# Attention outputs and the next row's x transposed by DMA instead of by TensorE

## The diff under test

The units `ot` of all rows and `xt` of rows 1 to 3 are gone, with their loads into `tok` and their copies out of PSUM; row 0's `xt`, whose tiles are still in SBUF, stay on TensorE. In their place SyncE issues DMA transposes from DRAM: one of 128 tokens x 1024 into `oT` for each tile of the output projection (`outs`, 64 of 256 KB, 4 buffers instead of 2), and one of 512 tokens x 1024 into `xn_T` for each quarter of the next row (`xt`, 12 of 1 MB, after the last v projection of the row). `oT` lies on memory that the feed-forward's `h_sb` also uses, so `outs` waits for the row's last f2, and the planner places an o four steps after it. In the order of one step's loads, `outs` and `xt` come behind the weights and the bias `bo`. The first projections of the next row start four steps into the last pair of heads.

```diff
+OTSLOTS = 4
-COST = {..., "ot": 2, "gt": 2, "xt": 2, "fl": 0, "p7": 1, "o7": 1}
+COST = {..., "gt": 2, "xt": 2, "fl": 0, "p7": 1, "o7": 1}
...
 def first_projections(r):
-    units = [("xt", r, t) for t in range(16)]
-    return units + [(w, r, 0, n) for n in range(4) for w in ("q", "k", "v")]
+    return [(w, r, 0, n) for n in range(4) for w in ("q", "k", "v")]
...
 def out_projection(r, tiles):
-    tiles = list(tiles)
-    units = [("ot", r, tiles[0])]
-    for i, mt in enumerate(tiles):
-        if i + 1 < len(tiles):
-            units.append(("ot", r, tiles[i + 1]))
-        units += [("o", r, mt, 0), ("o", r, mt, 1)]
-    return units
+    return [("o", r, mt, n) for mt in tiles for n in range(2)]
...
-        if kind in ("ot", "o"):
-            return self.rows_stored(r, unit[2]) + (5 if r == self.R - 1 else 3)
+        if kind == "o":
+            return max(self.rows_stored(r, unit[2]) + (6 if r == self.R - 1 else 4), self.step["f2", r, 1, 7, 3] + 4)
...
-            whole = 12 * 8 + (32 if l // 32 == 7 else 0)
+            whole = 12 * 8
...
-                free = bool(part) and (late or not (part[0][0] == "xt" and self.has(g, "xt")))
+                free = bool(part) and (l // 32 < 7 or l % 32 >= 4)
...
+        for n, (_, r, mt, _) in enumerate(self.out_tiles):
+            s = max(self.rows_stored(r, mt) + 1, step["f2", r, 1, 7, 3])
+            if n >= OTSLOTS:
+                s = max(s, step[("o",) + self.out_tiles[n - OTSLOTS][1:3] + (1,)])
+            put(sp, s, "outs", n)
+        for r in range(1, R):
+            for n in range(4):
+                put(sp, max(step["v", r - 1, PAIRS - 1, 3], self.ln_step(r, 4 * n + 3) + 5), "xt", r, n)
...
-                "tok": 0, "w1": 1, "w2": 1, "wq": 1, "bv": 1, "wo": 1, "bo": 1, "x": 2, ...
+                "outs": 2, "xt": 2, "w1": 1, "w2": 1, "wq": 1, "bv": 1, "wo": 1, "bo": 1, "x": 2, ...
...
-        oT = es.enter_context(nc.sbuf_tensor("oT", [128, 2, DT, 128], BF16))
+        oT = es.enter_context(nc.sbuf_tensor("oT", [128, OTSLOTS, DT, 128], BF16))
...
-            if kind == "tok":
...
-                eng.dma_start(out=tok[:, n % TOKSLOTS, :], in_=src[u[2] * 128:(u[2] + 1) * 128, :]).then_inc(*TOK[n % TOKSLOTS].up(n, 16))
+            if kind == "outs":
+                n = t[1]
+                _, r, mt, _ = plan.out_tiles[n]
+                eng.wait_ge(*OSTG[mt // 4 % 2].at(plan.rows_stored(r, mt) // STEPS - 1))
+                eng.wait_ge(*FILL.at(("f2", r, 1, 7, 3)))
+                if n >= OTSLOTS:
+                    eng.wait_ge(*FILL.at(("o",) + plan.out_tiles[n - OTSLOTS][1:3] + (1,)))
+                eng.dma_start_transpose(out=oT[:, n % OTSLOTS], in_=od[r % 2][mt * 128:(mt + 1) * 128, :]).then_inc(*OUTS[n % OTSLOTS].up(n, 16))
+            elif kind == "xt":
+                r, n = t[1], t[2]
+                eng.wait_ge(*FILL.at(("v", r - 1, PAIRS - 1, 3)))
+                for k in range(2):
+                    eng.wait_ge(*XNST[k].at((r, 4 * n + 2 + k)))
+                eng.dma_start_transpose(out=xn_T[:, :, n * 512:(n + 1) * 512], in_=xnd[r % 2][n * 512:(n + 1) * 512, :]).then_inc(*XTL[n].up(r, 16))
...
                 if n == 0:
                     eng.wait_ge(*WOL.at(r))
-                    eng.wait_ge(*ACT.at(("oT", r, mt)))
+                    eng.wait_ge(*OUTS[at % OTSLOTS].at(at))
...
-            elif u[0] == "ot":
-                _, r, mt = u
-                turn = plan.turn[u]
-                eng.activation(oT[:, mt % 2], ps_t[plan.bank[turn]][:, :, :], AF.Identity)._wait_ge(*FILL.at(u)).then_inc(*ACT.up(("out of bank", turn)))
...
-            elif kind == "xt":
-                _, r, t = u
-                v(eng.tensor_copy(xn_T[:, :, t * 128:(t + 1) * 128], ps_t[plan.bank[turn]][:, :, :]), out)
```

More of the change, by code:

```diff
@@ L50 @@
 TOKSLOTS = 3
+OTSLOTS = 4
 WQSLOTS = 4
 RING = 4
-COST = {"q": 8, "k": 8, "v": 8, "o": 8, "f1": 8, "f2": 8, "ot": 2, "gt": 2, "xt": 2, "fl": 0, "p7": 1, "o7": 1}
+COST = {"q": 8, "k": 8, "v": 8, "o": 8, "f1": 8, "f2": 8, "gt": 2, "xt": 2, "fl": 0, "p7": 1, "o7": 1}
 def row_projections(r, p):
@@ L190, in place_row @@
                     queue = stream
-                elif free and part[0][0] == "xt":
-                    queue = part
                 elif inside or able and hurry:
@@ L234, in banks @@
                 held = None
-        self.token_tiles = [u for u in self.order if u[0] in ("ot", "gt", "xt")]
+        self.token_tiles = [u for u in self.order if u[0] == "gt"]
+        self.out_tiles = [u for u in self.order if u[0] == "o" and u[3] == 0]
+        self.out_index = {u[1:3]: n for n, u in enumerate(self.out_tiles)}
         self.token_index = {u: n for n, u in enumerate(self.token_tiles)}
@@ L259, in loads @@
         for n, u in enumerate(self.token_tiles):
[L260 to L268, removed]
+            s = step[self.token_tiles[n - TOKSLOTS]] if n >= TOKSLOTS else 0
+            put(pool, max(s, self.rank_step(u[1], 15) + 7), "gather", n)
+        for n, (_, r, mt, _) in enumerate(self.out_tiles):
[6 more added lines that the diff above has]
+                put(sp, max(step["v", r - 1, PAIRS - 1, 3], self.ln_step(r, 4 * n + 3) + 5), "xt", r, n)
         for r in range(R):
@@ L346, in loads @@
         rank = {"pow": 0, "gather": 1, "scatter": 1, "oadd": 2, "oadd7": 3, "comb": 3, "cvw1": 4, "cvwq": 4, "cvw2": 4, "cvwo": 4, "base": 5,
-                "tok": 0, "w1": 1, "w2": 1, "wq": 1, "bv": 1, "wo": 1, "bo": 1, "x": 2, "ostage": 3, "scst": 2, "scld": 2, "combld": 2, "xnst": 4, "basest": 4}
+                "outs": 2, "xt": 2, "w1": 1, "w2": 1, "wq": 1, "bv": 1, "wo": 1, "bo": 1, "x": 2, "ostage": 3, "scst": 2, "scld": 2, "combld": 2, "xnst": 4, "basest": 4}
         for tasks in sp + pool:
@@ L425, in _write_program @@
     BASE0, XN0 = signals("BASE0", 2), signal("XN0")
-    TOK, GATH = signals("TOK", TOKSLOTS), signals("GATH", TOKSLOTS)
+    GATH, OUTS, XTL = signals("GATH", TOKSLOTS), signals("OUTS", OTSLOTS), signals("XTL", 4)
     WQ0, WQL, BVL = signals("WQ0", WQSLOTS), signals("WQL", WQSLOTS), signals("BVL", 2)
@@ L550, in emptied @@
         u = plan.turns[turn]
-        if u[0] == "ot" or u[0] == "xt" and u[1] == 0:
+        if u[0] == "xt":
             return ACT.at(("out of bank", turn))
@@ L639, in task @@
                 if r > 1 and p == 0 and c < 2:
-                    eng.wait_ge(*FILL.at(("ot", r - 2, ST - 1)))
+                    eng.wait_ge(*OUTS[plan.out_index[r - 2, ST - 1] % OTSLOTS].at(plan.out_index[r - 2, ST - 1]))
                 eng.dma_start(out=od[r % 2, c * 512:(c + 1) * 512, p * 128:(p + 1) * 128].rearrange("(q p) d -> p q d", p=128), in_=ostg[:, b % 2]).then_inc(*OSTG[b % 2].up(b, 16))
@@ L721, in task @@
                 eng.wait_ge(*VEC.at(("index", r)))
-                eng.wait_ge(*FILL.at(plan.token_tiles[n - TOKSLOTS]))
+                if n >= TOKSLOTS:
+                    eng.wait_ge(*FILL.at(plan.token_tiles[n - TOKSLOTS]))
                 if r == 0:
@@ L797, in bank_free, with x_there @@
                 eng.wait_ge(*emptied(plan.follows[plan.turn[u]]))
+        def x_there(r, n):
+            if r == 0:
+                eng.wait_ge(*ACT.at(("xnT", 0, 4 * n + 3)))
+            else:
+                eng.wait_ge(*XTL[n].at(r))
         def unit(u):
@@ L809, in unit @@
                 if p == 0:
-                    eng.wait_ge(*(ACT if r == 0 else VEC).at(("xnT", r, 4 * n + 3)))
+                    x_there(r, n)
                 if n == 0:
@@ L825, in unit @@
                         mm = eng.matmul(bank[:, i * 128:(i + 1) * 128], xn_T[:, k, kt * 128:(kt + 1) * 128], wq_sb[:, w % WQSLOTS, k, :], start=(k == 0), stop=(k == DT - 1))
[L826 to L830, removed]
-                else:
-                    eng.wait_ge(*(GATH if kind == "gt" else TOK)[n % TOKSLOTS].at(n))
+            elif kind in ("xt", "gt"):
+                if kind == "xt":
+                    eng.wait_ge(*ACT.at(("xn0", u[2])))
+                    src = xn0[:, u[2], :]
+                else:
+                    n = plan.token_index[u]
+                    eng.wait_ge(*GATH[n % TOKSLOTS].at(n))
                     src = tok[:, n % TOKSLOTS, :]
@@ L851, in unit @@
                 _, r, mt, n = u
+                at = plan.out_index[r, mt]
                 if n == 0:
                     eng.wait_ge(*WOL.at(r))
-                    eng.wait_ge(*ACT.at(("oT", r, mt)))
+                    eng.wait_ge(*OUTS[at % OTSLOTS].at(at))
                 heads = heads_of(u)
                 for k in range(heads):
-                    mm = eng.matmul(bank[:, :], oT[:, mt % 2, k, :], wo_sb[:, k, n * 512:(n + 1) * 512], start=(k == 0), stop=(k == heads - 1))
+                    mm = eng.matmul(bank[:, :], oT[:, at % OTSLOTS, k, :], wo_sb[:, k, n * 512:(n + 1) * 512], start=(k == 0), stop=(k == heads - 1))
             elif kind == "f1":
@@ L961, in unit @@
                 gelu(u[1], u[2], 32 + u[3])
-            elif u[0] == "ot":
-                _, r, mt = u
```

(11 more changed lines are left out.)

## What the kernel has to compute

```python
# x: (32, 2048, 1024) f32; D = 1024, 16 heads of 64, F = 4096
xn = layernorm(x)
q, k, v = (heads(xn @ w.T + b) for w, b in ((wq, bq), (wk, bk), (wv, bv)))
attn = softmax(q @ k.T / 8)                     # per head, 2048 x 2048
a = merge(attn @ v) @ wo.T + bo                 # the output projection

scores = xn @ w_router                          # one per token
top, idx = top_k(scores, S // 2)                # 1024 tokens of the 2048
sel = take(xn, idx)
f = xn + scatter_add(idx, sigmoid(top) * (gelu(sel @ W1 + b1) @ W2 + b2))
return x + a + f
```

## Baseline

| | |
|---|---|
| time, median of 3 | 3314.48 us |
| the profiled execution | 3315.09 us |
| its span, slowest core | 3313.2 us |
| TensorE busy (matmul) | 3097.8 us, 93% |
| ScalarE busy | 2328.7 us, 70% |
| VectorE busy | 1678.0 us, 51% |
| chain that ended last | TensorE 80%, VectorE 8%, DMA 5%, ScalarE 4%, issue 3% |
| data by the queue of SyncE's DMAs | 306.14 MB, 29.8% of the 16 engines' span |

### Its profile

One profiled execution on the slowest core, in us unless ns is written; L12 is line 12 of the kernel. 1 busy time (PEld: TensorE's weight loads), 2 busy tenths in 40 slices (PEclk: granted clock), 3 DMA queues, 4 the chain that ended last, 5 costly groups with the idle time before them and its releaser, 6 DMA issues.

```text
span 3313.2 us, 95986 instructions; the slowest of 8 cores (3285.1 to 3313.2 us)
## 1 busy us (share of the span) xinstructions
PE 3097.8 (93%) x39184; PEld 1960.4 (59%) x39184; DVE 1678.0 (51%) x3076; ACT 2328.7 (70%) x2672; POOL 373.3 (11%) x377
## 2 busy tenths in 40 slices
PE   5778899999999999999999999998999999999987
PEld 3444476558655567656755557754865546756753
DVE  5666633772365773572256684376236464155122
ACT  5667665876676886786667786687667687688664
POOL 1331000100122000100022100010002200000011
PEclk9889899999999999999999999999999999999998
DMA  8689846533455344432355543352345432242257
GB/s 216 172 142 182 156 135 147 147 115 119 108 105 142 113 125 126 132 110 85 113 126 95 167 126 105 129 133 93 111 117 105 98 102 72 80 109 74 71 109 134
DMA packets 205651, 401.49 MB, mean 121 GB/s; under 512 B 90800, under 2 KB 94960, under 8 KB 195056
## 3 DMA queue, kind: packets, MB, share of 16 engines
q1 hardware_dynamic: 183328, 306.14, 29.8%
q0 software_dynamic: 21904, 89.21, 17.6%
HBM read 300.02 MB, written 146.64 MB: 135 GB/s over the span
## 4 chain that ended last, share of the span: by engine, by line
PE 80%; DVE 8%; DMA 5%; ACT 4%; issue 3%; POOL 0%; SPq 0%; POOLq 0%; DVEq 0%; ACTq 0%
PE ps_f L876 14%; PE ps_s L891 14%; PE ps_v L907 13%; PE ps_f L814 12%; PE ps_f L865 11%; PE ps_f L825 7%; PE ps_f L857 6%; ACT attn L937 3%; DMA xst<-x 2%; PE ps_t L836 2%; DVE gs L1124 1%; DVE gy L1134 1%; DVE bn L1018 1%; DVE h_sb L1119 1%; DMA tok<-xnd,idxu 1%
## 5 line engine op out<-in xcount | busy, mean ns | idle before, releaser
L937 ACT ACTIVATE attn<-ps_s 128x1024 bf16<-128x1024 f32 x2048 | 1981.0, 1025 | 863.3 <-PE ps_s L891 841.0
L907 PEld LDWEIGHTS ps_v<-v_sb,attn 128*128 128x128 bf16 x16384 | 624.1, 98 | 218.8 <-issue 97.9
L907 PE MATMUL ps_v<-v_sb,attn 128*128 128x65 bf16 x16384 | 676.9, 194 | 60.2 <-DVE ostg L1210 40.9
L891 PE MATMUL ps_s<-q_sb,k_sb 64*128 64x512 bf16 x4096 | 641.1, 385 | 45.1 <-ACT attn L937 36.1
L876 PEld LDWEIGHTS ps_f<-w_sb,h_sb 128*128 128x128 bf16 x8192 | 459.8, 98 | 84.3 <-issue 84.0
L876 PE MATMUL ps_f<-w_sb,h_sb 128*128 128x128 bf16 x8192 | 499.2, 219 | 0.5 <-issue 0.4
L865 PE MATMUL ps_f<-xng_T,w_sb 128*128 128x512 bf16 x2048 | 489.0, 383 | 5.3 <-DVE gy L1134 3.7
L814 PE MATMUL ps_f<-xn_T,wq_sb 128*128 128x512 bf16 x1984 | 477.0, 384 | 12.2 <-DVE q_sb L1160 10.9
L865 PEld LDWEIGHTS ps_f<-xng_T,w_sb 128*128 128x128 bf16 x2048 | 182.4, 98 | 292.5 <-issue 108.5
L814 PEld LDWEIGHTS ps_f<-xn_T,wq_sb 128*128 128x128 bf16 x1984 | 175.4, 98 | 291.5 <-issue 117.5
L1134 DVE TENSOR_SCALAR gy<-ps_f,hb 128x512 f32<-128x512 f32 x256 | 192.3, 751 | 169.6 <-PE ps_f L865 165.3
(11 more groups left out here) (97 smaller groups left out, 1740.1 us busy)
## 6 DMA issues: line engine op xcount, KB each, us to landing
w_sb<-w1d SPq DMA_DIRECT2D x256, 256.0 KB, 2.8
w_sb<-w2d SPq DMA_DIRECT2D x64, 1024.0 KB, 5.1
out<-ost POOLq DMA_DIRECT2D x64, 512.0 KB
xst<-x SPq DMA_DIRECT2D x48, 512.0 KB, 5.1
out<-xst SPq DMA_DIRECT2D x48, 512.0 KB, 4.5
wq_sb<-wqkvd SPq DMA_DIRECT2D x92, 256.0 KB, 3.5
tok<-od SPq DMA_DIRECT2D x64, 256.0 KB
od<-ostg SPq DMA_DIRECT2D x126, 128.0 KB
```

Of the source, the lines that this page charges most:

```text
L891: mm = eng.matmul(ps_s[i][:, par * 512:(par + 1) * 512], k_sb[64 * par:64 * par + 64, p % 2, kt * 128:(kt + 1) * 128], q_sb[64 * par:64 * ...
L907: mm = eng.matmul(ps_v[:, par, q * 65:(q + 1) * 65], attn[:, g % 2, i, par, q * 128:(q + 1) * 128], v_sb[:, p % 2, kt, par, 0:65], start=( ...
L937: eng.activation(attn[:, g % 2, i].rearrange("p a q -> p (a q)"), ps_s[i][:, :], AF.Exp, scale=0.125)._wait_ge(*SCORE.at((g, i))).then_inc ...
```

## Forecast, written ahead of the run

TensorE, busy for 93% of the span, was taken to set the pace. About 81 us off (70 of transposes, 5.1 and 6.1 of waits) and 15 added gave 3314 - 81 + 15, about 3250 us, range 3205 to 3325.

## Measured

About level: a run takes 0.4% more time than it did.

The changed kernel is slightly slower: 1.004 of the kernel before (95% interval 1.003 to 1.005), with medians of 3329.32 us against 3315.76 us over 22 executions each.

The account below looks back on a forecast made before the run.

Parts of the forecast that it names:

- 11 of waits taken off: On TensorE's own path: 5.1 us of waits for loaded attention-output tiles and 6.1 us for their copies out of PSUM go.
- About 15 us for the last row and late first tiles: At the output projection: about 15 us added for waits; the chain already showed 11.75 us in the last row.
- The work taken off TensorE, about 70 us: On TensorE: 112 units of 8 transposes go, 896/1152 of the group's 90.0 us, about 70 us.
- SyncE's queue, amid the f2 phase, as the way to a slower kernel: In f2: four 1 MB transposes delay the next w2 slab some 70 us, three rows ending near 3440 us; "a real chance".
- A plain load's time as a measure of the transposing one: On SyncE's queue: at the plain rate, 5.1 us per 1 MB, a row's four transposes need about 20 us, costing little.
- the rival's four times: On SyncE's queue: each 1 MB transpose takes 20 us, four times a plain load's 5.1 us; "a real chance".
- the prediction's price: On TensorE: transposes priced by their share of the group's busy time, 90.0 us for 1152.

## Looking back

### Why the prediction was wrong

The prediction was 3250 us, faster by about 64 us; measured was 1.004 of the kernel before, about 13 us slower.

**The main cause** of the outcome is the moment at which the attention's outputs are fetched. In the changed kernel their buffers lie on the feed-forward's memory, so the first tiles of a row's output projection can be fetched only when the row's last f2, the end of its feed-forward, is done. Just then the DMA engines turn from idle (a share of 0.03 in the 10 us before the start of row 1) to full (0.95 to 1.33), and SyncE is held for 26.5 us by the four transposes. The load of the scores, which VectorE ranks first in a row, stands behind them, VectorE waits for it, and TensorE waits for VectorE: 18.5, 20.3 and 12.6 us at the starts of rows 1 to 3. It comes out of these stops at half of its clock. A stop of 8.0 us in the last row has another chain, a scatter and a store; together they are 59 us on the slowest core. With the same transposes issued before the last f2, out of other memory, the three stops fell to at most 2.4 us, and the kernel took 0.9911 of the time before instead of 1.004, a return of about 43 us (0.0129 of 3315). The rush of DMAs after the last f2 is in the kernel before as well (a share of 1.03 on the same core); there the first tiles were already in SBUF. The Trainium skill (DMA: Bandwidth & Descriptors, Rules for kernel authors) says to issue a DMA early and wait for it late so that its fixed cost is hidden. This pair of runs agrees, and early issue hid more than a fixed cost here: the same four transposes held SyncE for 6.05 us ahead of the rush and for 26.50 us in it.

On the slowest cores the account closes. TensorE's busy time fell by 46 us, where 70 were forecast, and the rest of the span grew by 59 us, where the forecast comes to 4 (15 added, 11 of waits taken off). 54 of the 59 us stand before the output projection's matmuls, whose wait went from 7.7 to 61.9 us.

Point by point:

- *About 15 us for the last row and late first tiles, since "elsewhere projections fill that gap".* This is the step that failed. It set one row's wait against the sum and took the four steps between the last f2 and the first o for enough. In row 1 the last f2 started at 877.6 us, three projections stood behind it, the first o started at 889.05 us, and it did start in time. But the tiles behind it, and the load of the scores behind them, needed more: the transposes held SyncE until 907.1 us, and the scores landed at 913.9 us. Three projections filled 9 us, and nothing filled the rest. The stops came to 59 us, of which the sum had 15.
- *The work taken off TensorE, about 70 us.* The count of transposes was right and their price too high. The group's busy time fell from 90.0 to 21.8 us, but a unit of eight overlaps the matmuls that follow it. Its 0.62 us of busy time (90.0 us over 144 units) is 0.45 us in the chain of the kernel before, where the next instruction starts that much later:

```profile
3197.10 0.45 PE ps_t L836 x8
3197.55 0.49 PE ps_v L907 x16
```

  The table behind this list gives the other part of the difference: TensorE does more of its work at half of its clock in the changed kernel. With that time counted half, as if at full clock, the 112 units took 57 us off TensorE's busy time, half a microsecond each, and the lower clock gave back 16 us of it.

- *SyncE's queue, amid the f2 phase, as the way to a slower kernel.* The mechanism was right and the place wrong. The four 1 MB transposes of a row held SyncE for 21.57 us in row 0, not 80, and cost one stop of 7.7 us for a w2 slab. It was the load of the scores, behind four transposes of 256 KB, that came late at each of three row starts. When that load was put first the kernel took 1.0045 of the time before all the same: then TensorE waited 49.8 us for the tiles, and its wait for VectorE fell from 60.9 to 15.4 us. Both came out of the same rush.
- *A plain load's time as a measure of the transposing one.* A median of 8.1 us to landing for 1 MB against 5.2 us for a plain slab is nearer to the plain rate than to the rival's four times. With plain DMAs in place of all transposing ones, which leaves out the transposition, the kernel took 3297 to 3301 us, so their form is worth some 32 us by an estimate. This and the 43 us of the moment overlap and are not to be added: in the rush, four plain loads held SyncE for 3.99 us instead of 26.50. The Trainium skill (DMA: Bandwidth & Descriptors, Latency and other measured facts) gives 261 GB/s for a DMA transpose with a non-contiguous middle dimension, and some 350 to 400 GB/s for a contiguous one. Here four of 1 MB held SyncE for 21.57 us beside the kernel's other transfers, which would be about 194 GB/s (an estimate, 4 x 1.05 MB in that time), below both, and the measurement decides.
- *The clock* was not in the sum. The mean granted clock of the two dies fell from 0.981 and 0.981 to 0.972 and 0.969. A part of that lies in the stops themselves, where it costs nothing; what it cost in busy time is the 16 us above.

| medians, us, over the six cores of each trace whose TensorE records are complete | TensorE busy | of it at half clock | rest of the span |
|---|---|---|---|
| kernel before | 3092.0 | 80.5 | 203.6 |
| changed kernel | 3051.1 | 112.3 | 252.7 |
| changed kernel, tiles fetched before the last f2 | 3048.3 | 108.1 | 217.9 |
| only the next row's x by DMA | 3064.3 | 75.8 | 201.0 |

With only the next row's x by DMA, 48 units fewer, and the outputs as before the change, the kernel took 0.9902 of the time before, about 31 us less. That this equals the 30 us that the prediction's price gives for 48 units is in part luck: counted at full clock they took 25 us off TensorE's busy time, and the rest came from a little less time at half clock and from shorter waits (table).

With the tiles fetched early and both parts by DMA (0.9911) the kernel is no faster than that, although 64 more units are gone. The table shows where they went. At full clock they are worth 32 us, but TensorE works 32 us longer at half of its clock, which takes back 16 us, and its waits are 17 us longer. On the slowest core of the kernel with early tiles they include 19.4 us for gathered tokens (15.2 us before the change) and 9.3 us at the output projection. Why the clock is lower there, and whether the outputs' part can win anything, was not tried.

### What to carry to other kernels

Work taken off the engine that sets the pace pays only if what replaces it is there in time at the one moment where it is needed first. Look at which buffer a load lands in and what that buffer waits for: moving a landing buffer onto memory that frees up late turns a prefetch into a wait, and all loads that were held back by the same event then start together. On a queue in program order, ask what stands behind a DMA that can hold the queue, and which engine waits for that in its own order.

### What was not expected of the hardware

- A DMA can hold the engine that issues it, and a transposing one does so more. For 256 KB it took 1.23 us of SyncE in the median and 17.49 us at most, where most plain loads took some 0.3 us. With plain loads in the same place the longest took 2.42 us, though a plain 1 MB slab took 9.71 us once in the kernel before. The long transposes go with full DMA engines: the same four that took 26.50 us in the rush took 6.05 us ahead of it. The view of the transposes' line (min/median/max ns):

```profile
L571 SPq DMA_TRANSPOSE oT<-od x64: 1118/1230/17489, 880.6 to 3272.6; - x64
```

- It moves its data in small packets. Those under 512 B rose from 90800 to 206128 in the page, by 115328 for 29.4 MB of transposed data (64 x 256 KB and 12 x 1 MB), about 255 B each if all of the increase is theirs; the share of SyncE's queue rose from 29.8% to 32.7% with the bytes the same (306.14 and 306.15 MB).
